# Softmax of a local-attention step: products in PSUM and one wide exponential in place of eight scaled ones, with the layer norm's shift folded into biases

## What was changed

`front` writes its product of scores and keys' inverse norms back to PSUM, multiplies it there by the queries' inverse norms, takes the maximum, and adds its negative into `srow`. ScalarE then makes one exponential of all 256 columns without scale or bias. The four transposes of a step stay on VectorE. In the layer norm the addition of the shift is left out, and the products of the up weights with the shift, six matmuls of one column in step 8 of each layer, are added to the six bias columns. At a layer's junction VectorE instead of ScalarE copies the shifted half of the split activations. The lags of the pipeline are named in a table, and the last steps are run by the same loop.

```diff
 def scores(l, k):                      # TensorE
...
+                if k == BIAS_STEP:
+                    pe.wait_ge(S["in_w1"], l * 16 + 16)
+                    pe.wait_ge(S["a_lp"], l + 1)
+                    for c in range(2 * FIC):
+                        mm(bank(5)[:, TH * SEQ + c:TH * SEQ + c + 1], w1[:, c * P:(c + 1) * P], lpf[:, 1:2], True, True,
+                           skip_group_check=True)
...
-            def exponents(l, k, hh):
...
-                for t in range(TH):
-                    n = hh * TH + t
-                    cols = slice(n * SEQ, (n + 1) * SEQ)
-                    m = activate(prob[:, cols], srow[:, cols], ACT.Exp,
-                                 scale=qfactor(k, hh)[:, t:t + 1], bias=qbias[:, n:n + 1])
...
+            def exponents(l, k):
+                act.wait_ge(S["a_sub"], l * STEPS + (k + 1))
+                if after(l, k, 1):
+                    act.wait_ge(S["a_pn"], l * STEPS + k)
+                activate(prob[:, :], srow[:, :], ACT.Exp).then_inc(S["a_p"], 1)
...
 def split_shifted(l, j):               # VectorE
...
-                dve.wait_ge(S["a_xh"], l * 2 * NH + 2 * (j + 1))
-                tt(low[0:DH, :], half(v, j)[0:DH, :], high[0:DH, :], ALU.subtract).then_inc(S["a_xs"], 1)
+                nc.vector.tensor_copy(by_row(high)[DH:P, :, 1:SEQ], by_row(half(v, j))[DH:P, :, 0:SEQ - 1])\
+                    .then_inc(S["a_xhs"], 1)
+                dve.wait_ge(S["a_xhs"], l * NH + (j + 1))
                 tt(by_row(low)[DH:P, :, 1:SEQ], by_row(half(v, j))[DH:P, :, 0:SEQ - 1], by_row(high)[DH:P, :, 1:SEQ],
                    ALU.subtract).then_inc(S["a_xs"], 1)
+                dve.wait_ge(S["a_xh"], l * NH + (j + 1))
+                tt(low[0:DH, :], half(v, j)[0:DH, :], high[0:DH, :], ALU.subtract).then_inc(S["a_xs"], 1)
...
 def front(l, k):                       # VectorE
...
                 dve.wait_ge(S["a_s"], at)
+                if k == BIAS_STEP:
+                    tt(lpf[:, 2:2 + 2 * FIC], lpf[:, 2:2 + 2 * FIC], bank(5)[:, TH * SEQ:TH * SEQ + 2 * FIC], ALU.add)\
+                        .then_inc(S["f_b"], 1)
                 s = ps[:, 4 * HALF:6 * HALF].rearrange("p (h n) -> p h n", h=2)[:, :, 0:TH * SEQ]
-                stt(srow[:, :].rearrange("p (h n) -> p h n", h=2), inv[:, k % 4, :, 0:TH * SEQ], 1.0 / L2_EPS, s,
-                    ALU.min, ALU.mult).then_inc(S["a_sm"], 1)
+                units = s.rearrange("p h (t k) -> p h t k", k=SEQ)
+                stt(s, inv[:, k % 4, :, 0:TH * SEQ], 1.0 / L2_EPS, s, ALU.min, ALU.mult).then_inc(S["a_sm"], 1)
                 dve.wait_ge(S["a_sm"], at)
-                nc.vector.tensor_reduce(least, srow[:, :].rearrange("p (u k) -> p u k", k=SEQ), AX.X, ALU.max,
+                dve.wait_ge(S["a_qf"], at)
+                q = qfac[:, :].rearrange("p (r t m) -> p r m t", r=2, m=SEQ)[:, k % 2, 0:SEQ:SEQ // 2, :]
+                tt(units, units, q.unsqueeze(3).to_broadcast([P, 2, TH, SEQ]), ALU.mult).then_inc(S["a_sc"], 1)
+                dve.wait_ge(S["a_sc"], at)
+                nc.vector.tensor_reduce(smax[:, :].rearrange("p (h t) -> p h t", h=2), units, AX.X, ALU.max,
                                         negate=True).then_inc(S["a_mx"], 1)
                 dve.wait_ge(S["a_mx"], at)
-                dve.wait_ge(S["a_qf"], at)
-                tt(qbias[:, :].rearrange("p (h t) -> p h t", h=2), least.rearrange("p (h t) -> p h t", h=2),
-                   qfac[:, :].rearrange("p (r t m) -> p r m t", r=2, m=SEQ)[:, k % 2, 0:SEQ:SEQ // 2, :], ALU.mult)\
+                tt(srow[:, :].rearrange("p (h t k) -> p h t k", h=2, k=SEQ), units,
+                   smax[:, :].rearrange("p (h t) -> p h t", h=2).unsqueeze(3).to_broadcast([P, 2, TH, SEQ]), ALU.add)\
                     .then_inc(S["a_sub"], 1)
...
 def ln_apply(l, j, b=bank(7)):         # VectorE
...
-                stt(b, b, lpf[:, 0:1], cen, ALU.mult, ALU.mult).then_inc(S["f_n0"], 1)
-                dve.wait_ge(S["f_n0"], at)
-                nc.vector.tensor_scalar(nrm, b, lpf[:, 1:2], None, ALU.add).then_inc(S["f_xn"], 1)
+                stt(nrm, b, lpf[:, 0:1], cen, ALU.mult, ALU.mult).then_inc(S["f_xn"], 1)
```

More of the change, by code:

```diff
@@ L45 @@
 SLOTS = 3
+BIAS_STEP = 8
+LAGS = dict(logs=1, inverse=1, scores=2, front=2, exps=3, sums=3, shares=3, turned=4, weighted=4, gather=4)
+WEIGHTED_AT = 1
 PE_AT = dict(out=((3, 3), (4, 0), (4, 2), (4, 2)), centre=(5, 1), var=(5, 2), gates=((6, 1), (6, 2), (6, 2)), ups=((6, 2), (7, 0), (7, 2)), down=(7, 2))
@@ L139, in program @@
         norm = sb("norm", 4 * 2 * NORM_N)
-        qbias, qfac = sb("qbias", UN), sb("qfac", 2 * TH * SEQ)
+        qfac = sb("qfac", 2 * TH * SEQ)
         srow, prob, probn, probt = (sb(n, UN * SEQ) for n in ("srow", "prob", "probn", "probt"))
@@ L217, in program @@
             xg_whole xg_high xg_low c2_xh c2_xl c2_g c2_sg c2_u c2_a hid_high hid_low c2_dn c2_out c2_v
-            a_lp a_tab a_xs a_vt a_pr a_sq a_swp a_rotm a_rot a_ss a_ln a_r a_s a_qf a_sm a_mx a_sub a_p
-            a_den a_rec a_xh split_h split_v split_qk0 split_qk1 a_pn a_pt a_pv a_o a_wo f_v1
-            f_xs f_ce f_sq f_var f_ln f_rs f_n0 f_xn f_up f_gg f_u f_dn f_v2 x3 a_vp a_lps
+            a_lp a_tab a_xs a_vt a_pr a_sq a_swp a_rotm a_rot a_ss a_ln a_r a_s a_qf a_sm a_sc a_mx a_sub a_p
+            a_den a_rec a_xh a_xhs split_h split_v split_qk0 split_qk1 a_pn a_pt a_pv a_o a_wo f_v1
+            f_xs f_ce f_sq f_var f_ln f_rs f_b f_xn f_up f_gg f_u f_dn f_v2 x3 a_vp a_lps
             a_tabs f_ga c3_t c3_th c3_s c3_xt c3_xte c3_d c3_ex c3_t3 c3_pt c3_bd c3_pool c3_u""".split()
@@ L304, in after, with live, of @@
             return not isinstance(l, int) or l * STEPS + k >= lag
+        def live(l, k, what):
+            return after(l, k, LAGS[what]) and k - LAGS[what] < STEPS
+        def of(l, k, what):
+            return back(l, k, LAGS[what])
         def back(l, k, lag):
@@ L526, in project @@
                 if k % HP == 0:
-                    pe.wait_ge(S["a_xh"], l * 2 * NH + 2 * (j + 1))
+                    pe.wait_ge(S["a_xh"], l * NH + (j + 1))
+                    pe.wait_ge(S["a_xhs"], l * NH + (j + 1))
                 if after(l, k, 2):
@@ L641, in gathered @@
             def gathered(l, k, slot):
-                pe.wait_ge(S["a_o"], l * STEPS + (k - 4 if slot == 0 else k - 3))
+                pe.wait_ge(S["a_o"], l * STEPS + (k - LAGS["weighted"] + (slot >= WEIGHTED_AT)))
             def cleared(l, k):
+                if k >= STEPS:
+                    return
                 s = k % HP
@@ L651, in cleared, with between @@
                                            (PE_AT["ups"][0], "f_u", FIC * at + 1), (PE_AT["ups"][2], "f_u", FIC * at + 3)):
-                    if place[0] + (place[1] > 0) == s:
+                    if place[0] + (place[1] >= WEIGHTED_AT) == s:
                         pe.wait_ge(S[done], count)
-            def between(l, j, s, slot):
+            def between(l, k, slot):
+                if k >= STEPS:
+                    return
+                j, s = divmod(k, HP)
                 if s < TH and slot in (0, 2):
@@ L680, in feed_forward, with layer @@
                     ff_down(l, j)
[L682 to L687, removed]
-                        cleared(l, k)
[L689 to L695, removed]
+            def layer(l, first=0, end=STEPS):
+                for k in range(first, end):
+                    if k < STEPS:
+                        project(l, k)
+                    between(l, k, 0)
+                    if live(l, k, "weighted"):
+                        cleared(l, k)
+                        weighted(*of(l, k, "weighted"))
+                    between(l, k, 1)
+                    if live(l, k, "scores"):
+                        scores(*of(l, k, "scores"))
+                    between(l, k, 2)
+                    if k < STEPS:
+                        norms(l, k)
+                    between(l, k, 3)
             layer(0)
@@ L700, in _ @@
             l = DEPTH - 1
[L701 to L704, removed]
+            layer(l, STEPS, STEPS + LAGS["weighted"])
             attention_out(l, 1, 0, HP)
@@ L838, in values @@
                 activate(val[:, j * TH + n // 2, (n % 2) * HALF:(n % 2 + 1) * HALF], bank(7), ACT.Copy).then_inc(S["a_vt"], 1)
-            def qfactor(k, hh):
-                return qfac[:, :].rearrange("p (r t m) -> p r t m", r=2, m=SEQ)[:, k % 2, :, hh * (SEQ // 2)]
-            def exponents(l, k, hh):
[L844 to L847, removed]
-                for t in range(TH):
-                    n = hh * TH + t
-                    cols = slice(n * SEQ, (n + 1) * SEQ)
-                    m = activate(prob[:, cols], srow[:, cols], ACT.Exp,
-                                 scale=qfactor(k, hh)[:, t:t + 1], bias=qbias[:, n:n + 1])
-                if hh == 1:
-                    m.then_inc(S["a_p"], 1)
+            def exponents(l, k):
[3 more added lines that the diff above has]
```

(66 more changed lines are left out.)

## The computation

```python
def attn_layer(x, Wqkv, qs, ksc, Wo):               # x is shift_tokens(x) of the caller
    q, k, v = jnp.split(x @ Wqkv, 3, -1)            # 16 heads of 64
    q = l2norm(q) * qs                              # l2norm(t) = t / max(|t|, 1e-12)
    k = l2norm(k) * ksc
    q = q * cos * scale + rotate_half(q) * sin * scale
    k = k * cos * inv + rotate_half(k) * sin * inv
    sim = einsum('bhwie,bhwje->bhwij', q, k) * 8.0
    attn = jax.nn.softmax(jnp.where(mask, sim, -big), -1)
    return einsum('bhwij,bhwje->bhwie', attn, v) @ Wo

def ffn_layer(x, g, bln, W1, b1, W2, b2):           # x is shift_tokens(x) of the caller
    mu = x.mean(-1, keepdims=True)
    var = ((x - mu) ** 2).mean(-1, keepdims=True)
    xn = (x - mu) / jnp.sqrt(var + 1e-05) * g + bln
    a, gate = jnp.split(xn @ W1 + b1, 2, -1)        # 341 each
    return a * gelu(gate) @ W2 + b2

for i in range(6):
    x = attn_layer(shift_tokens(x), ...) + x
    x = ffn_layer(shift_tokens(x), ...) + x
```

## The kernel as it stood

| What | Before |
|---|---|
| median of 3 runs | 1414.32 us |
| profiled execution's own time | 1411.63 us |
| span in its trace | 1409.7 us |
| TensorE matmuls busy | 1220.6 us, 87% |
| VectorE busy | 1024.0 us, 73% |
| ScalarE busy | 872.9 us, 62% |
| GpSimd busy | 832.1 us, 59% |
| mean granted TensorE clock | 0.957 |
| chain that ended last | PE 44%, ACT 19%, issue 13%, DVE 12%, POOL 10% |

### Profiler output for the unedited kernel

One profiled execution on the slowest core, in us unless ns is written; L12 is line 12 of the kernel. 1 busy time (PEld: TensorE's weight loads), 2 busy tenths in 40 slices (PEclk: granted clock), 3 DMA queues, 4 the chain that ended last, 5 costly groups with the idle time before them and its releaser, 6 DMA issues.

```text
span 1409.7 us, 36265 instructions
## 1 busy us (share of the span) xinstructions
PE 1220.6 (87%) x14280; PEld 807.9 (57%) x14280; DVE 1024.0 (73%) x2166; ACT 872.9 (62%) x1898; POOL 832.1 (59%) x690
## 2 busy tenths in 40 slices
PE   8899899889998778888888888988898879896687
PEld 4577587668886455555455545554555455553365
DVE  3665568777776788887778877887788778884476
ACT  1010088745554778777777776777777777773376
POOL 0344252258887877766666666667666766661043
PEclk9899999989999999999999999999999999996899
DMA  7001000131100001001000110000000100000000
GB/s 327 1 0 45 23 1 1 40 116 50 45 23 1 3 3 47 2 18 47 19 3 17 32 35 3 17 21 32 16 18 19 36 14 17 20 2 1 0 1 15
DMA packets 8301, 39.92 MB, mean 28 GB/s; under 512 B 1176, under 2 KB 2072, under 8 KB 7472
## 3 DMA queue, kind: packets, MB, share of 16 engines
q1 hardware_dynamic: 8112, 37.36, 7.6%
HBM read 36.83 MB, written 0.52 MB: 26 GB/s over the span
## 4 chain that ended last, share of the span: by engine, by line
PE 44%; ACT 19%; issue 13%; DVE 12%; POOL 10%; DMA 0%; ACTq 0%; POOLq 0%; DVEq 0%; SPq 0%
PE ps L318 44%; ACT prob L752 7%; ACT scratch L752 4%; POOL scratch L1419 3%; ACT norm L752 3%; DVE swp_odd L1258 2%; POOL probn L1419 2%; POOL region_h L1419 2%; DVE w L1294 2%; POOL swp_odd L1419 2%; POOL x_res L1419 1%; DVE scratch L1258 1%; ACT region_h L752 1%; ACT L923 1%; DVE scratch L995 1%
## 5 line engine op out<-in xcount | busy, mean ns | idle before, releaser
L752 ACT ACTIVATE prob<-srow,qbias,qfac 128x32 f32<-128x32 f32 x768 | 253.9, 405 | 85.9 <-POOL probn L1419 75.6
L752 ACT ACTIVATE scratch<-ps 128x512 f32<-128x512 f32 x310 | 172.4, 588 | 127.4 <-PE ps L318 106.0
L1294 DVE STREAM_TRANSPOSE w<-probn 32x256 f32<-32x256 f32 x384 | 167.3, 436 | 56.7 <-POOL probn L1419 29.9
L1419 POOL TENSOR_TENSOR scratch<-scratch,trig 128x512 f32<-128x512 f32 x96 | 122.7, 1279 | 135.0 <-DVE scratch L1258 135.0
L1419 POOL TENSOR_TENSOR ghid_low<-region_h,ghid_high 128x512 fp32r<-128x512 f32 x94 | 129.6, 1403 | 117.9 <-ACT ghid_high L752 116.7
L1419 POOL TENSOR_TENSOR swp_odd<-swp_odd,trig 128x512 f32<-128x512 f32 x96 | 122.9, 1280 | 96.4 <-DVE swp_odd L1258 96.4
L318 PE MATMUL ps<-w,region_a 128*64 128x128 f32 x1536 | 112.6, 292 | 54.0 <-DVE w L1294 54.0
L752 ACT ACTIVATE region_h<-ps 128x512 f32<-128x512 f32 x144 | 85.1, 593 | 104.6 <-PE ps L318 102.8
L318 PEld LDWEIGHTS ps<-w,region_a 128*64 128x64 f32 x1536 | 88.5, 144 | 100.7 <-DVE w L1294 55.3
L1419 POOL TENSOR_TENSOR x_res<-x_res,scratch 128x512 f32<-128x512 f32 x48 | 64.8, 1354 | 119.8 <-DVE scratch L998 87.7
L318 PE MATMUL ps<-xs_high,w_high 128*128 128x512 f32 x192 | 91.1, 475 | 27.5 <-ACT norm L752 14.4
(11 more groups left out here) (218 smaller groups left out, 3115.1 us busy)
## 6 DMA issues: line engine op xcount, KB each, us to landing
l2w<-in_l SPq DMA_DIRECT2D x24, 512.0 KB, 4.0
region_a<-in_gw SPq DMA_DIRECT2D x9, 768.0 KB, 4.4
region_b<-in_l SPq DMA_DIRECT2D x1, 4612.0 KB, 25.3
region_a<-in_ew SPq DMA_DIRECT2D x2, 2048.0 KB, 12.7
l2w<-in_l SPq DMA_DIRECT2D x6, 384.0 KB, 3.2
region_b<-in_l SPq DMA_DIRECT2D x1, 2068.0 KB, 7.6
w<-in_w SPq DMA_DIRECT2D x1, 1220.0 KB, 6.2
l2w<-in_l SPq DMA_DIRECT2D x6, 192.0 KB, 2.4
```

The costliest lines, as they stand in the source:

```text
L752: return nc.scalar.activation(out, in_, func, **kw)
L1294: nc.vector.transpose(pbd4[rows, k % 2, :, rows], probn[rows, :].rearrange("p (u k) -> p u k", k=SEQ))\
L1419: return nc.gpsimd.tensor_tensor(out, a, b, op)
```

## Measured

The kernel now needs 2.9% less time.

The kernel after takes 1373.38 us, median of 4 runs (1366.86 to 1375.19), beside 1414.14 us for the kernel before on the same chip. The ratio is 0.9711, 95% interval 0.9671 to 0.9750: 2.9% or 41 us faster. The profiled execution took 1375.19 us, its span in the trace is 1373.4 us. It is the slowest of the four, with a mean granted TensorE clock of 0.948; the fastest had 0.959.

A forecast was written before the change was run, and what follows sets the result against it. No engine was taken as full: the three wait in turn, with VectorE nearly the limit in steps without feed-forward work. +19, -48 and -9 us gave -38, cut to about -32 for contention: 1382 us, between 1350 and 1418.

The forecast's parts named there:

- 6 us taken off for contention: On the whole sum: the gain of 38 us was reduced for contention to about 32 us.
- the number of exponentials: ScalarE, each attention step: eight exponentials of 0.40 us become one of 0.42 us, so it loses about 2.2 us a step.
- about half of the steps become VectorE-bound at 6.9 to 7.2 us and lose some 0.4 us: +19 us: Half of the 96 attention steps: VectorE's added 0.69 us a step makes it the limit, costing 19 us in all.
- about 1 us should reach the end: Other half of the steps, released from ScalarE: about 1 of its 2.2 us remains after VectorE's 0.69; -48 us.
- Norm's shift 9 us, the junction a little: Feed-forward chain: dropping the shift saves 0.75 us twelve times; moving half a split to VectorE shortens each junction; together -9 us.
- Six narrow matmuls a layer cost a few us: TensorE, each layer: the added narrow matmuls cost a few us.
- The rival that VectorE, on the path nearly everywhere, would bring 1440 us: All steps: VectorE at 7.6 us delays transposes and TensorE; most of 66 us shows, about 1440 us; slower had chance 0.14.

## Looking back

### Why the prediction was right in sign and size, and where its steps failed

The kernel was forecast at 1382 us and took 1373.4 us. The forecast's sum was -48 us for half of the steps, +19 us for the other half, -9 us for the feed-forward chain and the junctions, and 6 us taken off for contention. `front` is VectorE's preparation of the exponentials: short in the kernel before, long (0.73 us more a step) in the kernel after. Four kernels, all with the folded shift and the moved split, give the account:

| | VectorE's short front | VectorE's long front |
|---|---|---|
| eight exponentials of 32 columns with scale and bias per partition | 1405.6 us (the old softmax) | 1428.8 us |
| one exponential of 256 columns | 1350.8 us (without the queries' norms and the maximum) | 1373.4 us (the kernel after) |

**The main cause: ScalarE's relief, 55 us.** With either front the exchange of the exponentials is worth the same, 54.8 and 55.4 us. Against it stand 23 us for VectorE's longer front, in either row, and 8.5 us more come from the rest of the change (1414.1 to 1405.6 us with the old softmax put back). -55 + 23 - 8.5 is -41 us. By the starts of `front`'s first instruction, one a step, the relief is worth 9.2 us a layer with the long front, of which 5.0 us lie in the two steps that begin behind the Gelus (23.05 against 18.02 us) and 3.8 us in five steps without feed-forward work (38.08 against 34.31 us). The forecast named this cause. It put both effects of the softmax together at -48 + 19 = -29 us, and they measured -32 us. The 6 us taken off for contention came from no row; no run shows them as a term of their own.

**Why the eight were dear.** The forecast laid the price to the number of exponentials, eight of 0.40 us in a step. Their number is a small part. Eight exponentials without per-partition scale and bias, with the long front, took 1378.3 us, 5 us over one exponential of 256 columns (ratios to before 0.9763 and 0.9711, whose intervals of ±0.004 just overlap); the same eight with a column of ones and a column of zeros as scale and bias took 1428.8 us. So 50 of the 55 us belong to the operands: 404 ns for 32 columns with them, 222 ns without, and 1.23 against 0.50 us for four in a row. The two products on VectorE were what made it possible to drop them. The Trainium skill ("ScalarE: Activation LUTs", section "What ACT_TABLE_LOAD costs") gives 186 ns + 0.833 ns a column without such operands and about 93 ns more for each. By that page, as estimates, 32 columns take 213 ns without and 399 ns with two, and 256 columns 399 ns; the traces agree with 222, 404 and 417 ns.

**The step that failed: "about half of the steps become VectorE-bound at 6.9 to 7.2 us and lose some 0.4 us: +19 us".** A layer has six quiet steps, 1 to 3 and 9 to 11, with almost no feed-forward work; a step's length is the distance between the starts of `front`. They did become VectorE-bound, but five of them together gained: 35.47 us before, 34.31 us after. Step 11 lost 0.97 us for another reason, told below. The forecast read the quiet steps from a single one right behind a junction, 6.54 us from transposes to transposes with 0.38 us of idle VectorE. The typical one before took 7.05 us, in a ring of waits through GpSimd, ScalarE and VectorE in which the four first exponentials held 1.23 us, and VectorE waited 0.53 us for a square. The exponential of 256 columns holds 0.32 us there, so the ring falls below VectorE's own 6.8 us. The limit after is close to the 6.9 us that the forecast named; the length before was mis-read.

**The other half, "about 1 us should reach the end": undersized in two steps a layer, oversized in the others.** Steps 7 and 15, which begin behind the Gelus and their table loads, became 4.6 us shorter a layer, 2.3 us each; VectorE's wait for ScalarE's square fell from 2.62 to 0.17 us in the steps shown. The six other steps with feed-forward work gained 0.7 us together and the two junctions 0.8 us, and even this was not the softmax: with the old softmax put back and the rest of the change kept they took 50.00 and 20.78 us a layer, less than the kernel after with 50.48 and 21.12 us. The two errors, too dear a quiet step and too much hope for most others, nearly cancelled; that the total came out close was luck in this part. With eight exponentials with scale and bias put back in steps 7 and 15 alone the kernel took 1382.5 us, 9 us more, where putting them back in every step costs 55 us: part of what those two steps gained was probably delay handed on from the steps ahead.

**Norm's shift 9 us, the junction a little: the sum right, its parts otherwise.** With the old softmax put back the rest of the change brings 8.5 us. By the starts of `front` three places became shorter against the kernel before. The junctions, steps 8 and 0, where VectorE now makes half of the split, are 0.7 and 0.5 us shorter (9.41 and 11.38 against 10.07 and 11.90 us), 7 us in six layers. VectorE waited there for ScalarE's copy, in the kernel before:

```profile
780.79 1.39 DVE L995 TENSOR_TENSOR xs_low<-y,xs_high 64x512 fp32r<-64x512 f32 x2 [1.33 <-ACT xs_high L752]
```

and makes its own in 0.42 us with the old softmax put back:

```profile
782.26 0.42 DVE L1248 CAST xs_high<-y 64x496 fp32r<-64x496 f32 x1
```

Step 13 is 0.56 us shorter (8.92 against 9.48 us). The change moved the copy of a layer's norm parameters on VectorE from there to step 8, because the six narrow matmuls need them; the copy took 0.61 us before and 0.16 us at its new place. Step 14, where the second half's norm is applied without its shift, is 0.4 us shorter (7.66 against 8.06 us), but step 6, where the first half's is, is not (7.94 against 7.82 us): VectorE waits 0.82 us there for ScalarE's square. Step 11, behind the narrow matmuls, and steps 7 and 15 give back 0.4 and 0.3 us a layer. So with the old softmax the split brings most and the fold little beyond step 14; neither was undone alone. In the kernel after, where ScalarE is relieved, steps 6 and 14 both became shorter (7.35 and 7.46 us).

**"Six narrow matmuls a layer cost a few us": right, though they stood in no term of the sum, and mostly by way of the clock.** In the profiled execution of the kernel after the granted clock fell to half behind them in all six layers, and step 11 took 8.04 us where it had taken 7.07: 5.8 us in all. With the exponentials with scale and bias put back in steps 7 and 15 alone the clock fell in one layer of the six; there step 11 took 9.14 us, in the other five 7.07 to 7.17 us.

**The rival that VectorE, on the path nearly everywhere, would bring 1440 us** needed its added work to show nearly whole. The added work is 70 us and shows with 23 us. Against the kernel with the short front and one exponential, steps 7 and 15 lose nothing (18.02 against 18.27 us a layer) and five quiet steps lose 1.7 us together (34.31 against 32.62 us), nearly half of the 3.65 us added to them, because VectorE had waited there for another engine.

### What to carry to other kernels

Before merging small activations, look at what each one reads: here a scale and a bias per partition took 182 of the 404 ns of an activation of 32 columns, and dropping them was worth 50 us where the merging was worth 5 us. The products on VectorE that took their place cost 23 us of it. In a software pipeline, price a change by the ring that closes in one step, following the ends in the timeline through every engine, and take several steps of each kind; the work of an idle-looking engine costs only what brings its own sum above that ring. Behind a burst of work on one engine, price the waits in the next step by themselves: here the two steps a layer behind the Gelus gave 4.6 of the 6.3 us.

### What was not expected of the hardware

Behind the one-column matmuls TensorE's granted clock fell in some layers and not in others of the same run, with the same instructions ahead: from 1.00 to 0.50 in all six layers of the kernel after, in one to four layers of the six other kernels with these matmuls, and in none of the kernel before at this step. A layer's step 11 was long where it had fallen: with eight exponentials without operands in steps 7 and 15 it took 8.77, 7.76 and 7.76 us in the three layers at 0.50, and 7.09 to 7.17 us in the three at 1.00. With eight exponentials with scale and bias in every step it took 7.67 or 7.68 us in all layers, one of them at 0.50: there the ring through ScalarE was the longer. What decides whether the clock falls stays open. So does a part of the 5 us between one wide and eight cheap exponentials, since the profiled runs differ by such falls too. The four runs of the kernel after probably differ by them as well: 1366.86 us at a mean granted clock of 0.959, and 1371.71 to 1375.19 us at 0.948 to 0.951.

The price of an activation's per-partition operands was the surprise. Constant columns of ones and zeros as scale and bias cost the same 404 ns as freshly written scales and biases (403 ns in the run with the old softmax), so it is not the wait for their producer. Activations in a row also overlap, so that the difference shows fully: four with operands take 1.23 us to the next instruction's start, four without 0.50 us, and one of 256 columns 0.32 us although its own duration is 0.42 us. On VectorE, a product of 256 columns with a broadcast factor, reading and writing PSUM, took 0.43 us, the same as from PSUM to SBUF.
